# State-space stage of a two-layer block: the product with C placed one step behind its scan, and the first chunk prepared through four PSUM banks

## The diff under test

The product with C (`weigh`) of step u is issued after the scan of step u+1. `hh` has three buffers instead of two, `hc` three instead of four. The first chunk's IN, CV, BD and DT pieces go through the four banks that later hold the decays; its skip pieces and the second chunk's IN pieces follow the first spread of C, through `rb`. The loads at the start are split and reordered, Silu follows each convolution piece, ez is followed by two VectorE operations instead of two of ScalarE, and GpSimd issues 4 of the 14 early scatters ahead of its two subtractions and 10 after them. The rest of the sync engine's order is as before.

```diff
+    NC = 3
+    NR = 3
...
+    early = ([(f"IN{e}", 0) for e in range(KE)] + [(f"CV{e}", 0) for e in range(KE)] + [("BD", 0)]
+             + [(f"DT{e}", 0) for e in range(KE)])
+    RING = 4
+    order = early + [(f"SK{s}", 0) for s in range(SUB)] + [(f"IN{e}", 1) for e in range(KE)]
+    order += [(ahead[n], chunk_of(ahead[n], q)) for q in range(NCH) for n in range(NU)
+              if n in ahead and chunk_of(ahead[n], q) is not None]
...
-        work = sb("work", [P, NB + 4, HALF, T])
-        bx, hc = work[:, 0:NB], work[:, NB:NB + 4]
+        work = sb("work", [P, NB + NC + NR, HALF, T])
+        bx, hc, hh = work[:, 0:NB], work[:, NB:NB + NC], work[:, NB + NC:NB + NC + NR]
...
+        prep_banks = [da[0][:, 0], da[0][:, 1], da[1][:, 0], da[1][:, 1]]
+
+        def home(g, p):
+
+            if (g, p) in early:
+                return prep_banks[turn[g, p] % RING]
+            return da[0][:, 0] if (g, p) == ("O1", NCH - 1) else rb[:]
...
+            sp.dma_start(vec[:], dram["vec1"]).then_inc(vec_in, 16)
+            sp.dma_start(w_si[:, :, E_IN:2 * E_IN], dram["w_si"][:, :, E_IN:2 * E_IN]).then_inc(w_si_in, 16)
+            sp.dma_start(xr[:], dram["xrT"][0:P]).then_inc(xr_in, 16)
             sp.dma_start(lg, dram["logits"]).then_inc(lg_in, 16)
-            sp.dma_start(vec[:], dram["vec1"]).then_inc(vec_in, 16)
-            sp.dma_start(w_si, dram["w_si"]).then_inc(w_si_in, 16)
-            sp.dma_start(xr[:], dram["xrT"][0:P]).then_inc(xr_in, 16)
+            sp.dma_start(w_si[:, :, 0:E_IN], dram["w_si"][:, :, 0:E_IN]).then_inc(w_skip_in, 16)
...
-            for n in range(NU):
-                extra(-1, n)
             def spread_rows(a):
                 j, k = a // TOPK, a % TOPK
                 if k == 0:
@@ -1396,7 +1411,11 @@
                                         rows[:, j % 2, :], None).then_inc(picks_out[j % 2], 16)
 
             pool.wait_ge(s_d, D_STEPS)
-            for a in range(PRE):
+            for a in range(PRE0):
+                spread_rows(a)
+            for n in range(NU):
+                extra(-1, n)
+            for a in range(PRE0, PRE):
                 spread_rows(a)
             for u in range(AHEAD):
...
+                act.activation(dr, src[0:DR], ACT.Copy).then_inc(s_dr, 1)
+                act.activation(brow, src[DR:DR + 2 * NST], ACT.Copy).then_inc(s_row, 1)
+                act.activation(bc3[p % 2][DR:DR + 2 * NST, :], src[DR:DR + 2 * NST], ACT.Copy).then_inc(s_hi, 1)
+                act.wait_ge(s_hi, p + 1)
+                act.sem_inc(drained, 1)
...
+            for e in range(KE):
+                take_in(0, e)
+            act.wait_ge(s_d, 2 * NJ + 1)
+            act.activation(ex[:, 1], ex[:, 0], ACT.Exp).then_inc(s_ex, 1)
+            for e in range(KE):
+                wait_filled(act, f"CV{e}", 0)
+                act.activation(cv[:, e], home(f"CV{e}", 0), ACT.Identity, bias=column("conv_b", e)).then_inc(drained, 1)
+                wait_drained(act, f"CV{e}", 0)
+                ins = act.activation(xs[0][:, e], cv[:, e], ACT.Silu)
+                if e == KE - 1:
+                    ins.then_inc(s_silu, 1)
+            take_rows(0)
+            for e in range(KE):
+                take_step(0, e)
+            wait_drained(act, f"DT{KE - 1}", 0)
+            halves = [slice(HALF * j, HALF * (j + 1)) for j in range(2)]
+            for both in halves:
+                act.activation(ez[:, both], ez[:, both], ACT.Exp, scale=-1.0).then_inc(s_ez, 1)
+            take_rest(0)
+            for j, both in enumerate(halves):
+                act.wait_ge(s_ez, j + 1)
+                act.activation(lw[:, both], ez[:, both], ACT.Ln, bias=1.0).then_inc(s_ln0, 1)
+            act.wait_ge(s_zero, NA)
+            for u in range(2):
+                decay(u)
+            for s in range(SUB):
+                take_skip(0, s)
+            for e in range(KE):
+                take_in(1, e)
             for u in range(STEPS):
...
+            def scale_w(loaded, cols, done):
+                dve.wait_ge(vec_in, 16)
+                dve.wait_ge(loaded, 16)
+                for k in range(KD):
+                    dve.tensor_scalar(w_si[:, k, cols], w_si[:, k, cols], vec[:, V1["norm_w"] + k:V1["norm_w"] + k + 1], None,
+                                      ALU.mult).then_inc(done, 1)
+
+            scale_w(w_si_in, slice(E_IN, 2 * E_IN), s_wi)
...
+                dve.wait_ge(s_ez, j + 1)
+                dve.tensor_scalar(w[:, cols], ez[:, cols], 1.0, None, ALU.add).then_inc(s_wm, 1)
+                dve.wait_ge(s_wm, 2 * j + 1)
+                dve.scalar_tensor_tensor(out=w[:, cols], in0=w[:, cols], scalar=-1.0, in1=ez[:, cols],
+                                         op0=ALU.add, op1=ALU.subtract).then_inc(s_wm, 1)
+            wait_drained(dve, f"DT{KE - 1}", 0)
+            for i in range(NA):
+                dve.memset(da[i][:, 1, 0:1], 0.0).then_inc(s_zero, 1)
+            for j in range(2):
+                cols = slice(HALF * j, HALF * (j + 1))
                 dve.wait_ge(s_wm, 2 * j + 2)
-                dve.tensor_tensor(w[:, cols], ez[:, cols], w[:, cols], ALU.subtract).then_inc(s_c, 1)
-                dve.wait_ge(s_c, j + 1)
-                dve.wait_ge(s_ln, 1)
-                dve.tensor_tensor(lw[:, cols], lw[:, cols], w[:, cols], ALU.add).then_inc(s_lw, 1)
+                dve.wait_ge(s_ln0, j + 1)
+                dve.tensor_tensor(lw[:, cols], lw[:, cols], w[:, cols], ALU.subtract).then_inc(s_lw, 1)
                 dve.wait_ge(s_lw, j + 1)
+                wait_drained(dve, f"DT{2 * j + 1}", 0)
                 dve.tensor_tensor(dl[0][:, cols], lw[:, cols], dl[0][:, cols], ALU.add).then_inc(s_dl, 1)
...
-            for u in range(STEPS):
+            def scan(u):
                 q, n = u // NU, u % NU
                 j = n // NST
+                if u == 0:
+                    dve.wait_ge(s_out, 32)
                 dve.wait_ge(s_bx, u + 1)
-                if u >= 2:
-                    dve.wait_ge(s_hc, u - 1)
-                if u >= 2 and ((u - 2) // NU) % 2 == 0:
-                    dve.wait_ge(s_carry, (u - 2) // NU // 2 * NU + (u - 2) % NU + 1)
+                if u >= NR:
+                    dve.wait_ge(s_hc, u - NR + 1)
+                    if (u - NR) // NU % 2 == 0:
+                        dve.wait_ge(s_carry, (u - NR) // NU // 2 * NU + (u - NR) % NU + 1)
                 dve.wait_ge(s_exp, (u + 1) * HALF)
                 if q % 2 == 1:
                     dve.wait_ge(s_fix, q // 2 * NU + n + 1)
-                dve.tensor_tensor_scan(hh[:, u % 2].rearrange("p i t -> p (i t)"), da[u % NA][:].rearrange("p i t -> p (i t)"),
+                dve.tensor_tensor_scan(hh[:, u % NR].rearrange("p i t -> p (i t)"), da[u % NA][:].rearrange("p i t -> p (i t)"),
                                        bx[:, u % NB].rearrange("p i t -> p (i t)"),
                                        0.0 if q % 2 == 0 else carry[:, n % NST, HALF * j:HALF * j + 1],
                                        ALU.mult, ALU.add).then_inc(s_scan, 1)
+
+            def weigh(u):
                 dve.wait_ge(s_cb, u + 1)
                 dve.wait_ge(s_scan, u + 1)
-                if u >= 4:
-                    dve.wait_ge(s_y, u - 3)
-                else:
-                    dve.wait_ge(s_out, 32)
-                dve.tensor_tensor(hc[:, u % 4], hh[:, u % 2],
+                if u >= NC:
+                    dve.wait_ge(s_y, u - NC + 1)
+                dve.tensor_tensor(hc[:, u % NC], hh[:, u % NR],
                                   cb[:].rearrange("p (o t) -> p o t", o=1).to_broadcast([P, HALF, T]), ALU.mult).then_inc(s_hc, 1)
+
+            dve.wait_ge(s_zero, NA)
+            scan(0)
+            for u in range(STEPS):
+                q, n = u // NU, u % NU
+                if u + 1 < STEPS:
+                    scan(u + 1)
+                weigh(u)
                 if n == 0 and q > 0:
                     finish(q - 1, 1)
...
+                to = home(g, p)
+                if (g, p) in early:
+                    if turn[g, p] >= RING:
+                        pe.wait_ge(drained, turn[g, p] - RING + 1)
+                elif not last_out:
                     pe.wait_ge(drained, turn[g, p])
...
+            for g, p in early:
+                piece(g, p)
+                if g == f"IN{KE - 1}":
                     pe.wait_ge(s_c0, 6)
                     pe.wait_ge(s_d, 2 * NJ + 1 + 1 + 1)
                     r = oh.rearrange("p a e -> p (a e)")
                     mm(ps_before, upper, r, start=True, stop=True).then_inc(s_mm, 1)
                     mm(ps_total, ones, r, start=True, stop=True).then_inc(s_mm, 1)
+            pe.wait_ge(s_id, 2)
+            pe.wait_ge(s_sel, 4)
+            spread(0)
+            for s in range(SUB):
+                piece(f"SK{s}", 0)
+            for e in range(KE):
+                piece(f"IN{e}", 1)
+            pe.wait_ge(s_diag, KE * TAPS + KE)
```

(113 more changed lines are left out.)

## The computation

```python
xn = resid * rsqrt(mean(resid * resid) + eps) * norm_w
skip = xn @ skip_w.T
x = xn @ in_w.T
x = silu(conv_b + sum(shifted(x, k) * conv_w[:, k] for k in range(4)))
delta = softplus((x @ wd1.T) @ wd2.T + wd2_b)
Bm, Cm = x @ wB.T, x @ wC.T
A = -exp(A_log)
# for every token t, in order
h = exp(delta_t[:, None] * A) * h + (delta_t * x_t)[:, None] * Bm_t[None, :]
y_t = h @ Cm_t
# and for all
out = resid + ((y + W_D * x) * silu(skip)) @ out_w.T
```

## Where the time went without the edit

| | before |
|---|---|
| median of 3 runs | 2411.29 us (2408.7 to 2415.53) |
| profiled execution, its own span | 2410.9 us |
| VectorE busy in the whole span | 1900.5 us, 79% |
| TensorE busy | 2085.1 us, 86% |
| GpSimd busy | 1151.4 us, 48% |
| ScalarE busy | 1443.1 us, 60% |
| stage starts (first instructions) | 614.0 us |
| first scan starts | 709.4 us |
| last product starts | 1660.4 us |
| third chunk's 118 us (944 to 1062): VectorE, TensorE, GpSimd, ScalarE busy | 111.9, 98.5, 101.1, 79.1 us |
| granted clock of TensorE in that chunk | 0.90 |

### Its profile

How to read it: one execution, slowest core, us unless ns; L and a number is a source line. 1 busy time by engine, 2 the same in 40 slices (tenths; PEclk the granted TensorE clock), 3 DMA queues, 4 the chain that set the end, 5 groups by cost and what they waited for, 6 DMA issues and landing times. The chain is left out here.

```text
span 2410.9 us, 38533 instructions
## 1 busy us (share of the span) xinstructions
PE 2085.1 (86%) x12332; PEld 1689.9 (70%) x12332; DVE 1900.5 (79%) x2512; ACT 1443.1 (60%) x2564; POOL 1151.4 (48%) x751
## 2 busy tenths in 40 slices
PE   7999999998668787878888888665899999999995
PEld 5888878887324455555555555454899999999995
DVE  7566666565338999999999999996788888888883
ACT  7434555443256767667767676643677667666762
POOL 1110111010057989797979797972143434434342
PEclk9999999999778898989898989676999999999997
DMA  9010110110232232323232313140666666666763
GB/s 296 27 44 31 38 43 17 43 44 27 81 105 90 79 108 79 110 81 106 81 108 81 118 70 111 69 160 33 238 207 231 205 228 204 222 217 204 239 198 91
DMA packets 109264, 287.31 MB, mean 119 GB/s; under 512 B 20742, under 2 KB 85654, under 8 KB 90294
## 3 DMA queue, kind: packets, MB, share of 16 engines
q1 hardware_dynamic: 94870, 267.45, 31.4%
q0 software_dynamic: 14304, 18.75, 4.4%
HBM read 239.54 MB, written 50.82 MB: 120 GB/s over the span
## 5 line engine op out<-in xcount | busy, mean ns | idle before, releaser
L1386 POOL TENSOR_TENSOR m_work<-m_ux,m_bb 128x1024 f32<-128x1024 f32 x256 | 600.1, 2360 | 71.4 <-DVE m_hh L1695 64.8
L1543 ACT ACTIVATE m_da<-m_dl,m_A 128x512 f32<-128x512 f32 (+1 forms) x512 | 332.0, 681 | 194.4 <-DVE m_hh L1695 193.1
L2136 PE MATMUL e_h<-e_xTh,e_w1h 128*128 128x256 f32 x1248 | 353.8, 283 | 7.4 <-DVE e_xTl L2072 5.4
L2136 PE MATMUL e_h<-e_xTl,e_w1h 128*128 128x256 f32 x1248 | 349.8, 280 | 0.0
L2136 PE MATMUL e_h<-e_xTh,e_w1l 128*128 128x256 f32 x1248 | 349.7, 280 | 0.0
L1705 DVE TENSOR_TENSOR m_work<-m_hh,m_cb 128x1024 f32<-128x1024 f32 x256 | 312.6, 1221 | 38.2 <-PE m_cb L1786 17.4
L1815 PEld LDWEIGHTS m_y<-m_ident,m_work 128*128 128x128 f32 x2048 | 287.2, 161 | 56.5 <-issue 39.6
L1815 PE MATMUL m_y<-m_ident,m_work 128*128 128x128 f32 x2048 | 320.6, 308 | 1.2 <-DVE m_work L1705 1.2
L1695 DVE TENSOR_TENSOR_SCAN m_hh<-m_da,m_carry,m_work 128x1024 f32<-128x1024 f32 x128 | 299.9, 2343 | 6.1 <-ACT m_work L1554 6.1
L1695 DVE TENSOR_TENSOR_SCAN m_hh<-m_da,m_work 128x1024 f32<-128x1024 f32 x128 | 292.1, 2282 | 11.6 <-ACT m_carry L1564 6.2
L2032 ACT ACTIVATE e_sg<-e_h,e_b 128x256 f32<-128x256 f32 x312 | 145.9, 468 | 202.9 <-PE e_h L2136 202.9
(11 more groups left out here) (300 smaller groups left out, 4928.4 us busy)
## 6 DMA issues: line engine op xcount, KB each, us to landing
m_bb<-scratch_bT SPq DMA_DIRECT2D x64, 1024.0 KB, 4.8
m_first<-in_w SPq DMA_DIRECT2D x20, 2048.0 KB, 8.8
e_w<-in_w SPq DMA_DIRECT2D x19, 2048.0 KB, 8.5
m_first<-in_w SPq DMA_DIRECT2D x20, 1024.0 KB, 11.0
e_w<-in_w SPq DMA_DIRECT2D x19, 1024.0 KB, 11.2
scratch_rec<-empty SPq DMA_DIRECT2D x39, 260.0 KB, 8.4
e_xg<-scratch_rec SPq DMA_DIRECT2D x39, 260.0 KB, 2.8
e_b<-in_b SPq DMA_DIRECT2D x39, 128.0 KB, 3.1
```

The source lines that it names most:

```text
L1386: pool.tensor_tensor(bx[:, u % NB], ux[:, cols], slot.to_broadcast([P, HALF, T]), ALU.mult).then_inc(s_bx, 1)
L1543: act.activation(da[u % NA][:, i, i:T], dl[q % 2][:, e, i:T], ACT.Exp, scale=A[:, at:at + 1]).then_inc(s_exp, 1)
L2136: last = mm(hbank[m % HR][:, j], w[i][:, k, cols], x[i][:, k], start=(p == 0 and k == 0 and j == 0), stop=(p == 2 and k == KD - 1 and j == 1),
```

## On the chip

Run time went up by 1.7%.

The changed kernel takes 2449.92 us (median of 5 runs, 2448.4 to 2461.47) against 2411.29 us: 1.017 times the time before, interval 1.0154 to 1.0185. It is slower by 39 us. The profiled execution, with a span of 2459.7 us, is the longest of the five, 11.5 us above their median, so only the differences inside the stage are read from it.

A forecast was written before the change was run, and what follows sets the result against it. The prediction took VectorE to set the pace, 3.52 us a step of scan and product. About 160 steps gaining 0.18 us give 29 us, taken as 27, with 0 us from preparation: 2384 us, range 2368 to 2399 us.

The forecast's parts named there:

- The gap inside a step goes: State-space stage, VectorE: product one step behind its scan saves 0.10 + 0.08 = 0.18 us a step, 29 us over 160 steps.
- Waits for TensorE stay: First 9 of a chunk's 32 steps: TensorE carries convolution and skip pieces; two steps take 7.34 us and do not gain.
- third state buffer: State-space stage: a third state buffer drops some waits for the carry copy, about 1 us a chunk.
- The first scan stays where it was: First chunk's preparation: first scan near 709 us again, a change of 0 us, give or take 5.
- The last skip piece: First chunk's preparation: last skip piece near 683 us, row loads behind it, 21.8 us from their first to the first scan.
- The named way to be slower: Late load chain moves first scan to 725 us, product keeps its gap, TensorE takes the rest: 2420 us; slower 0.04.
- three product buffers in place of four cost the time: Rival in the experiments: three product buffers cause the loss; product behind its own scan stays near 2450 us; no chance given.
- GpSimd or TensorE could not feed faster steps: Rival to moving the emptying later: GpSimd or TensorE can't feed faster steps, 2440 us or more; no chance given.

## Looking back

### Why the prediction was wrong

The forecast was 2384 us, 27 us faster; the kernel took 2449.92 us, 39 us slower. The main cause: the lag (the product with C one step behind its scan) gave the scans a lead of one step over the products, and with them over TensorE's pieces (the projections and convolutions of the next chunk and the output of the last), which are released by the products. ScalarE still emptied each piece ahead of the decays that the scans need. VectorE's scans waited 88.3 us for ScalarE in place of 12.3 us. With the product put back behind its own scan, and all else of the change kept, the kernel took 2416.03 us; with the lag kept and ScalarE's emptying of the pieces moved one step later in its queue it took 2404.87 us; with the lag alone in the kernel before it took 2449.98 us.

- **The gap inside a step goes: right.** Forecast were 0.18 us less a step where nothing else limits. A free step of a chunk that starts from a zero state went from 3.52 to 3.31 us; scan to product fell from 2.38 to 2.19 us. Over the stage (first scan to last product): 992.0 us less 110 us of VectorE's waits (88.3 + 21.5) leaves 882 us; before, 951.0 less 29 us (16.4 + 12.3) leaves 922 us. So the lag saved 40 us: 19 us of VectorE's busy time by overlap (900.5 to 881.5) and 21 us of short gaps. The forecast had 29 us, on 160 of the 256 steps.
- **Waits for TensorE stay: right in kind.** In the part with the convolution pieces two steps took 7.34 us before and after, and the product's waits for the spread row of C went from 16.4 to 21.5 us. The forecast's third state buffer, which was to drop some 8 us of waits for ScalarE's copy of the carried state, dropped none: they were 6.2 us in all before and 11.0 after.
- **The step that failed: ScalarE was given no place in the sum.** The forecast asked which data a scan and a product exchange and whether TensorE or GpSimd could keep up, and had of ScalarE only its copy of the carried state, as 1 us a chunk to be gained. It gave no reason for taking ScalarE's other waits as nothing, and did not follow the chain product, piece, emptying, decays, scan. ScalarE's queue ran in its order in every window read here. It waited 4.77 us for one DT piece and 7.77 us for an output piece while the decays behind them stood in the queue; for 3.45 and 6.03 us of that the scan whose buffer they need had ended, and they could have run. By the Trainium skill, Perfetto Trace Analysis, section "Tensor Engine Instruction (MATMUL, LD_WEIGHTS)", the ACT queue is strict FIFO; the trace agrees with that.

  At the DT piece 2.12 us had been spare before the change; the scan's lead took 3.41 us, and the piece came 1.61 us later behind its product, 1.51 of it in matmuls that ran at half the granted clock, so the scan then waited 2.90 us.

  Over the stage the waits ahead of scans rose by 76 us, and those of products by 5 us. Of the 76 us, 50.0 stand right behind a piece that ScalarE had waited for. The other 26 stand behind blocks of ScalarE's own work (Silu, or exponential and logarithm) with two table loads each; 13 of these 14 blocks end a stretch of work that began behind a wait of 2.4 to 4.1 us for a piece. The 81 us lost and the 40 us saved give the 41 us by which the stage grew; as the 40 us are what is left of the stage without its waits, that the sum closes proves nothing. The three runs named above do.
- **The first scan stays where it was: right, near enough.** The preparation was expected to change it by 0, give or take 5 us. From the stage's first load to the first scan it took 5.5 us more in the changed kernel's profile, but 1.6 and 1.9 us more in two other runs with the same preparation. The last skip piece, forecast for 683 us, came 70.6 us after the stage's first load in the former and 66.2 and 66.1 us after it in the latter (forecast 69). From the first row load behind it to the first scan it was 26.1 to 26.8 us, not the 21.8 that were taken over from before. With the product behind its own scan the new preparation with its buffers cost 3.7 us of the whole time. It is no part of the main cause.
- **The named way to be slower was another.** It had the first scan at 725 us and a gap that does not close, for 2420 us in all (the 16 us of the later scan alone would give 2427). The gap closed; the order in a third engine's queue cost the time.
- **Even mended, the lag brings less than forecast.** With the emptying moved the gain is 7.5 us (2412.34 to 2404.87), not 27. The stage shortens by 9 us: of about 42 us saved (942.2 - 62.7 of waits leaves 880, against 922), some 34 went to waits, 28.9 us for TensorE and 33.8 for ScalarE in all. None of the latter stands right behind a piece that ScalarE had waited for. 31.8 us stand behind its blocks with two table loads of 1.28 us each, 18.6 of them where the emptying that was moved now stands directly ahead of an exponential and a logarithm (2.2 before the change). Whether moving the emptying alone, without the lag, would gain as much was not tried, so the 7.5 us are not shown to be the lag's.

Two rivals fell. That three product buffers in place of four cost the time is refuted by the run with the product behind its own scan, which has three and took 2416.03 us, and by the one with the later emptying, which has three and the lag and took 2404.87 us. That GpSimd or TensorE could not feed faster steps is refuted as the cause of the 39 us by the latter, too.

A third is left in part: TensorE's clock. From the first scan to the last product its granted clock was 0.86 before the change and 0.84 after it, 0.83 with the lag alone, and 0.85 both with the product back behind its own scan and with the emptying moved. TensorE's busy time there rose by 10.7 us (754.5 to 765.2), so longer matmuls by themselves can hold a quarter of the 41 us at most. The clock may be an effect of the waits as well as a part of the cause: how much of them it made longer, as at the DT piece, was not separated.

### What to carry to other kernels

Before shifting one operation against another, list everything that its completion releases, on all engines, and ask in whose queue those followers stand ahead of work that the shifted chain needs. A third engine that is far from fully busy (60% here) can still be the limit: what tells its slack is what it waits for. One that waits for the pacing engine (186.6 us here) is ahead; after the shift it waited for something else. And whatever hangs on the shifted operation is to be shifted with it: one step in ScalarE's queue turned 1.7% slower into 0.3% faster. Look then at what the shifted work has come to stand next to: here it was a block of table loads.

### What the runs showed of the hardware

- Two VectorE operations of which neither reads the other overlap: the product takes 1.20 us and the next scan starts 1.12 us after it; the scan takes 2.28 us and the next product starts 2.19 us after it, where it had started 2.38 us after the scan that it reads. A dependency between neighbours costs 0.19 us here.
- With the lag the product takes 1.20 us where it starts without a wait (232 of 256); behind a wait it takes 1.22 us, as all products did before the change. The scans' mean durations did not change beyond 0.006 us.
- A table load of ScalarE took 1.28 us, and the next instruction began 0.01 to 0.02 us after it. A block with two of them kept it busy for 5.6 us (926.61 to 932.20) ahead of the next decays.
- The same 16 matmuls took 2.05 us at a granted clock of 1.00 and 3.56 us where it was 0.52 on average (917 to 920.3 us).
